# A two-layer transformer: layer 1's gate computed in the norm ahead, ten rows of scores ahead, another order at the group norm

**Trace summary.** How to read it: one execution, slowest core, us unless ns; L and a number is a source line. 1 busy time by engine, 2 the same in 40 slices (tenths; PEclk the granted TensorE clock), 3 DMA queues, 4 the chain that set the end, 5 groups by cost and what they waited for, 6 DMA issues and landing times.

```text
span 197.7 us, 4068 instructions; the slowest of 8 cores (192.7 to 197.7 us)
## 1 busy us (share of the span) xinstructions
PE 181.8 (92%) x1466; PEld 145.0 (73%) x1466; DVE 117.3 (59%) x303; ACT 105.5 (53%) x229; POOL 93.4 (47%) x97
## 2 busy tenths in 40 slices
PE   7898799989999999999999989799969897999992
PEld 2646677655889999999999758566546454879982
DVE  6528887512555764555546549798657467755543
ACT  4217529684145766666664346934637784064440
POOL 8813990299001978888777034491423880000000
PEclk9969999999958999999999999999999999999999
DMA  4999450005200389988898300000000000000001
GB/s 117 248 300 309 152 163 1 3 2 159 83 0 0 99 231 212 275 241 255 262 284 250 81 3 0 0 0 2 4 2 4 1 3 2 0 0 3 0 3 53
DMA packets 9459, 18.84 MB, mean 95 GB/s; under 512 B 1440, under 2 KB 4288, under 8 KB 9440
## 3 DMA queue, kind: packets, MB, share of 16 engines
q1 hardware_dynamic: 9152, 18.24, 32.1%
q10 hardware_dynamic: 288, 0.34, 0.5%
HBM read 18.28 MB, written 0.26 MB: 94 GB/s over the span
## 4 chain that ended last, share of the span: by engine, by line
PE 73%; DVE 12%; ACT 4%; issue 3%; DMA 3%; POOL 1%; SPq 1%; DVEq 0%; ACTq 0%; POOLq 0%
PE ps L772 23%; PE ps L813 10%; PE ps L1121 4%; PE ps L108 4%; PE ps L559 3%; DMA wmod<-in_wmod 3%; PE ps L288 3%; PE ps L151 2%; PE ps L550 2%; PE ps L577 2%; PE ps L523 2%; PE ps L1071 2%; PE ps L1110 2%; PE ps L422 2%; PE ps L247 1%
## 5 line engine op out<-in xcount | busy, mean ns | idle before, releaser
L712 POOL TENSOR_TENSOR w_lo<-w_raw,w_hi 128x768 fp32r<-128x768 f32 x30 | 55.1, 1842 | 33.4 <-ACT w_hi L704 23.9
L772 PE MATMUL ps<-q_rows,w_hi 128*128 128x256 f32 x240 | 46.0, 290 | 0.0
L772 PEld LDWEIGHTS ps<-q_rows,w_hi 128*128 128x128 f32 x240 | 38.7, 198 | 0.4 <-issue 0.4
L772 PE MATMUL ps<-q_rows,w_lo 128*128 128x256 f32 x120 | 34.5, 288 | 0.0
L813 PE MATMUL ps<-w_hi,q_rows 128*128 128x256 f32 x120 | 26.2, 285 | 0.3 <-DVE q_rows L857 0.3
L704 ACT ACTIVATE w_hi<-w_raw 128x768 fp32r<-128x768 f32 x24 | 20.1, 845 | 9.3 <-PE ps L813 8.8
L772 PEld LDWEIGHTS ps<-q_rows,w_lo 128*128 128x128 f32 x120 | 23.7, 198 | 0.0
L108 PE MATMUL ps<-warm 128*128 128x512 bf16 x58 | 20.5, 458 | 1.3 <-DVE warm L1704 1.3
L813 PEld LDWEIGHTS ps<-w_hi,q_rows 128*128 128x128 f32 x120 | 20.6, 191 | 0.5 <-DVE q_rows L857 0.5
L849 DVE TENSOR_TENSOR ps<-probs,ps 128x256 f32<-128x256 f32 x22 | 9.4, 429 | 19.5 <-PE ps L802 19.4
L1376 POOL TENSOR_SCALAR_AFFINE_SELECT probs<-probs 128x256 f32<-128x256 f32 (+1 forms) x24 | 11.6, 490 | 15.4 <-ACT probs L1224 15.2
(11 more groups left out here) (176 smaller groups left out, 356.6 us busy)
## 6 DMA issues: line engine op xcount, KB each, us to landing
w_raw<-in_w_tiles SPq DMA_DIRECT2D x30, 384.0 KB, 4.4
wmod<-in_wmod SPq DMA_DIRECT2D x8, 256.0 KB, 4.9
w_attn<-in_w_attn SPq DMA_DIRECT2D x4, 320.0 KB, 5.6
w_attn<-in_w_attn SPq DMA_DIRECT2D x2, 512.0 KB, 10.1
wmod<-in_wmod SPq DMA_DIRECT2D x1, 1024.0 KB, 10.7
x_tokens<-in_x ACTq DMA_DIRECT2D x1, 256.0 KB, 3.2
w_attn<-in_w_attn SPq DMA_DIRECT2D x1, 256.0 KB, 8.0
q_rows<-max_rows SPq DMA_DIRECT2D x16, 2.0 KB
```

The lines of the kernel that those rows point to most:

```text
L712: g.tensor_tensor(w.lo[t % W_SLOTS][:], w.raw[:, t % RAW_SLOTS, :], w.hi[t % W_SLOTS][:].bitcast(F32), ALU.subtract)\
L772: mm = pe.matmul(c.ps[:, up_bank(n), part * T:(part + 1) * T], a[:, at:at + P], b[:, k, :], start=(first and e == 0), stop=(last and e == ...
```

**Starting point.**

| what | value |
|---|---|
| median of 3 runs | 200.45 us (198.99 to 207.59) |
| profiled execution: its time / its span | 199.84 us / 197.7 us |
| spans of the 8 cores | 192.7 to 197.7 us |
| PE busy | 181.8 us (92%) |
| DVE busy | 117.3 us (59%) |
| ACT busy | 105.5 us (53%) |
| POOL busy | 93.4 us (47%) |
| chain that ended last | PE 73%, DVE 12%, ACT 4%, issue 3%, DMA 3% |

**Task.**

```python
# for each of two layers (x: 256 x 256 a core; c: its condition vector)
# modulation: c_silu @ wmod gives shift, scale and gate for each half of a layer
h = norm(x) * (1 + scale) + shift
# layer 1's attention, 16 heads of two units each, 4 key/value heads
q1, q2, k1, k2 = rope(...)
a1 = softmax(q1 @ k1.T * 0.25 + causal)          # 256 x 256 a head
a2 = softmax(q2 @ k2.T * 0.25 + causal)
out = (a1 - lam * a2) @ v
mean, var = over the 256 tokens and the 32 features of each head
out = (out - mean) * rsqrt(var + 1e-5) * gn_w + gn_b
y = out.reshape(T, 512) * (1 - 0.2) @ Wo
x = x + f(gate) * y                              # the gate is folded into Wo by columns
# f(gate) = sign(gate) * max(|gate|, 0.25)
```

**Patch.** The gate's product and VectorE's four gate steps move from the attention loop to the norm ahead of it (`norm1a`), and the projection that writes the gate's bank waits for them; ten `keep_clock` matmuls there become one and five. Rows run 10 chunks ahead instead of 12. At the group norm, `means(1)` stands before the last set, `variances(0)` and `rstd(0)` one chunk later, `coefficients(0)` after the loop, `coefficients(1)` before `spread(2)`, and `project(1)` before `means(2)`. From set 4 on, ScalarE does `invert` before the chunk's exponentials instead of after them.

```diff
-def norm_vector(v, c, s, wait_x):
+def norm_vector(v, c, s, wait_x, between=None):
...
         v.bn_aggr(c.moments[:, t, :], c.stats[:, t, :]).then_inc(sems.moments_done, 1)
+    if between is not None:
+        between()
...
# qkv_tensor_project
+        if q.gate is not None and bank == q.gate.gate_bank:
+            pe.wait_ge(q.gate.sems.gate_sized, q.gate.i + 1)
...
-ROWS_AHEAD1 = 12
+ROWS_AHEAD1 = 10
-MOMENTS0, AVERAGE0, SPREAD0, VARIANCE0, RSTD0, COEFFICIENTS0 = 18, 19, 19, 20, 21, 22
+MOMENTS0, AVERAGE0, SPREAD0, VARIANCE0, RSTD0 = 18, 19, 19, 21, 22
+BOTH_LOGS_FROM = 4
...
# attention1_tensor: sums
-        if n == 1:
-
-            pe.wait_ge(mo.sems.gate_sized, mo.i + 1)
...
-    gate_tensor(pe, c, mo)
     for m in range(CHUNKS):
...
+    means(1)
     sums(SETS - 1)
     values(SETS - 1)
-    means(1)
     variances(1)
 
     pe.wait_ge(o.exp_done, CHUNKS)
     project(0)
+    project(1)
     means(2)
-    keep_clock(pe, c, 2, 1)
     variances(2)
-    project(1)
     project(2)
     project(3)
...
# attention1_scalar
             log_sums(n)
+            if n >= BOTH_LOGS_FROM:
+                invert(n)
         exps(m)
-        if n is not None:
+        if n is not None and n < BOTH_LOGS_FROM:
             invert(n)
...
# attention1_vector
-        if GATE1_FROM <= m < GATE1_FROM + GATE_STEPS:
-            gate_vector(v, c, mo, m - GATE1_FROM)
...
-        if m == COEFFICIENTS0:
-            coefficients(0)
     moments(1)
+    spread(1)
     scale_set(SETS - 2)
-    spread(1)
+    coefficients(0)
     scale_set(SETS - 1)
     take_group(GROUPS - 1)
     moments(2)
+    coefficients(1)
     spread(2)
-    coefficients(1)
     coefficients(2)
...
# TensorE's program
-            keep_clock(pe, c, 2, 10)
+            keep_clock(pe, c, 2, 1)
+            gate_tensor(pe, c, mo1a)
+            keep_clock(pe, c, 2, 5)
             norm_tensor(pe, c, norm1a)
...
# VectorE's program
-            norm_vector(v, c, norm1a, lambda t: v.wait_ge(moe.sems.x_added, t + 1))
+            norm_vector(v, c, norm1a, lambda t: v.wait_ge(moe.sems.x_added, t + 1), lambda: gate_vector(v, c, mo1a, 0))
+            gate_vector(v, c, mo1a, 1)
             modulation_vector(v, c, mo1a)
             norm_vector_h(v, c, norm1a)
+            gate_vector(v, c, mo1a, 2)
+            gate_vector(v, c, mo1a, 3)
```

More of the change, by code:

```diff
@@ L62 @@
 ROWS_AHEAD0 = 9
-GATE1_FROM = 5
 FILLS = 2 + GROUPS
@@ L1058, in y1_bank, with attention1_tensor @@
     return 4 + t
-def attention1_tensor(pe, c, q, o, mo, next_mo):
+def attention1_tensor(pe, c, q, o, next_mo):
     ps = c.ps
@@ L1265, in attention1_scalar, with attention1_vector @@
     rstd(2)
-def attention1_vector(v, c, o, mo):
+def attention1_vector(v, c, o):
     ps = c.ps
@@ L1488, in program @@
         q0.w_pieces, q1.w_pieces = 1, 4
+        q0.gate, q1.gate = None, mo1a
         q0.v, q0.plain, q0.stacks_count = v0, True, 4
@@ L1585, in _ @@
             pe.wait_ge(bf_done, 2)
-            attention1_tensor(pe, c, q1, o1, mo1a, mo1b)
+            attention1_tensor(pe, c, q1, o1, mo1b)
             keep_clock(pe, c, 2, 4)
@@ L1751, in _ @@
             v.wait_ge(lam_step, 4)
-            attention1_vector(v, c, o1, mo1a)
+            attention1_vector(v, c, o1)
             add_vector(v, c, o1, lambda t: c.ps[:, y1_bank(t), 0:D])
```

**Effect.** The edit cost 3.4% of the run time.

The changed kernel takes 207.6 us (median of 4 runs, 204.82 to 209.23) against 199.94 us (median of 4). The ratio, from the executions of 207.86 and 204.82 us, is 1.0338, 95% interval 1.0276 to 1.0401: slower by 3.4%, where 198.7 us was forecast.

What follows compares the result with a forecast made beforehand. Layer 1's attention was taken as bound mostly by TensorE in program order, plus the norm ahead; gains of 1.0 + 1.2 + 0.5 less 1.6 us lost took 199.8 to 198.7 us, range 196.8 to 200.6.

Steps and rivals of the forecast that it cites:

- the loss from the ten rows: Attention loop: two score rows moved in from the prologue and later turns of maxima lose 2.2 to 3 us, 1.6 net.
- The transfers of the maxima: Attention loop: maxima turned two chunks nearer their use, about 2.3 us of TensorE work between; three uses stall 0.5 to 0.9 us.
- The strongest way to the other side: Attention loop: transfers of maxima exceed 3.2 us behind busy ScalarE, three uses stall over 1.3 us each; kernel takes 201.0 us.
- the moved rows: Two rows of scores going from the prologue into the attention loop, costing about 0.7 us later.
- The prologue: Ahead of the first key chunks: two rows, two clock matmuls and the gate's 0.87 us leave; at most 1 us gain survives.
- The gate out of the loop: Attention loop: VectorE's gate steps leave; the last needed one held the second sums back 1.66 us; 1.2 us gain counted.
- The gate's steps in the norm cost nothing: Norm ahead of the attention: the moved gate steps fall into VectorE's idle time, so no cost.
- The variances one chunk later: Group norm: putting the variances one chunk later takes away a stall of 0.48 us, counted as 0.5.
- the tail even: After the last variances: one projection taken out gains 0.4 us; group 2's coefficients before the last spread cost that again.
- The sum at full clock: Whole kernel: 1.0 + 1.2 + 0.5 us gained, 1.6 lost net, so about 1.1 us faster.

**Why the prediction was wrong.**

The forecast was 198.7 us with a range of 196.8 to 200.6; the kernel takes 207.6 us.

**The main cause, and the step that failed: TensorE's waits were counted only at their length, and the clock was given no term at all.** In the changed kernel TensorE idles 1.9 us ahead of the key chunk that needs the last maxima (key chunk 18), and 0.62 and 0.51 us at the end of the group norm. On most cores its clock then falls to half: for 3.4 us behind the first (4 of 8 cores), for 10.2 us from the last projection into the MLP (5 of 8). Half of these 13.6 us, 6.8 us, is lost on a core that has both, and the slowest of eight cores is the time. The number that shows it: with the 1.9 us filled by eight matmuls on a constant tile, the wait itself left in full, no core lost its clock in the attention or behind it and the kernel took 201.2 us. With the rows twelve chunks ahead again, which brings the wait back to the 0.44 us of the kernel before, it took 197.7 us.

**The second step that failed: the loss from the ten rows, put at 1.6 us net.** At full clock it is 3.75 us, measured from the first row chunk to the modulation behind the attention (45.02 us, against 41.27 with twelve rows), and nothing of it is hidden: from the sixth sums to the modulation both take 13.1 us. The kernel would have come out at the upper end of the range or just over it by this alone: the 201.2 us with the wait filled have this loss and no loss of clock there. The clock is the rest, some 6 of the 7.7 us between 199.9 and 207.6.

The Trainium skill's page "TensorE: Matmul & The Clock Gate" (The HAM clock gate; HAM oscillation — how this bites in real kernels) says that TensorE's clock is halved when it has idled. It tells of a kernel that falls into this at every wait for a DMA between groups of matmuls, and it says that the number of slow matmuls at a kernel's start varies from run to run. The traces agree in this: 1.2 instead of 2.4 GHz behind a wait for a transfer, and not each time. They go further in one point: the waits in the page's example are longer than the 1.9 us that were enough here on 17 of 28 cores.

**How sure the two parts are.** Over all profiled kernels with the 1.9 us wait unfilled, 17 of 28 cores fell to half clock right behind it; without that wait, or with it filled, none of 32. With the new order of the group norm unfilled, 8 of 32 cores fell at the last projection; with the old order, or with the gaps filled, none of 28. (Cores that ran at 0.81 throughout the attention are not counted.) Filling the last gaps alone brought 202.3 us, the old order at the group norm alone 203.3 us (one run). The fall at the group norm is not a matter of idle length alone: the old order idles 0.29, 0.50, 0.49 and 0.26 us there (core 6 of the kernel before) and kept its clock behind them on 20 of 20 cores. Whether the new place of the gaps or the clock matmul that was taken out with it makes the difference was not tested apart.

The wait also seems to make the later loss likelier: 5 of 8 profiled cores with it, 0, 1 and 2 of 8 without. The mean clocks of all executions point the same way. In the four of the changed kernel, 18 of 32 cores have a mean of 0.958 or less, which the kernels that had only the first stretch reach on none. With twelve rows, with the wait filled or with earlier turns, 7 of 120 cores have 0.966 or less, which the long stretch and the short fall at the start give together (0.964 on both profiled cores with the earlier turns that have the two). One core of the changed kernel had the later loss without the earlier one, so the first stretch isn't needed for it; how the wait acts on it stays open. Open too: the kernel before with ten rows and nothing else had the wait but kept its clock on the four cores that can be judged, where the kernels with the gate's new place lost it on 17 of 24.

**Point by point.**
- *The transfers of the maxima: three uses stall 0.5 to 0.9 us each.* Right for the first two (0.54 and 0.65 us), wrong for the third, the key chunk of the last pair: 1.9 us, where it had waited 0.45 us before. From turn to use it took 3.7 us and not 2.8 to 3.2 (the turn, 0.6 us behind an exponential, the copy, then two transfers whose issues start 0.6 us apart, the second 1.63 us from there to landing), and TensorE had only 1.8 us of work to cover it and not 2.3. In the kernel before, two key chunks more stood between this turn and its use, and the rows had run out there too. The strongest way to the other side had the condition right, over 3.2 us behind a busy ScalarE, but had it at all three uses and had no clock in its 201.0 us. The prediction's own terms also add up to more than it says: three stalls of 0.9 and 0.7 us for the moved rows are 3.4 us, not 3.
- *The prologue: at most 1 us of its gain survives, and 1.0 us in the sum.* Nearly nothing did. From the first row chunk to the first sums it was 11.61 us before and 11.53 after; the first two key chunks wait for the transfers of their maxima (1.2 and 0.4 us).
- *The gate out of the loop: 1.2 us.* Too small by itself: with twelve rows ahead, the way between the first sums and the second is 1.7 us shorter. In the changed kernel it is 1.0 us shorter, since one of the stalls (0.54 us) lies on it, so being near 1.2 there is chance.
- *The gate's steps in the norm cost nothing.* Right: from the start of the two last additions of the layer before to the first row chunk 16.0 us in both kernels.
- *The variances one chunk later, 0.5 us; the tail even.* The wait for the first variances fell from 0.48 to 0.25 us, half of what was counted. From the sixth sums to the modulation 13.43 us became 13.05. Small, and in the right direction. What was not seen is that the new order puts a gap ahead of the last projection, where three projections had run back to back, and that with it the clock falls on some cores.
- *The sum at full clock: 1.1 us faster.* It was 1.6 us slower (43.45 to 45.02 us from the first row chunk to the modulation): 3.75 us lost by the ten rows, 2.2 us gained by the gate's move and the new order, as the 41.27 us with twelve rows show. Of the loss, 1.5 us is the growth of the wait at key chunk 18 and 1.2 us the two other stalls. With the turns of the maxima two chunks earlier and still ten rows, the path takes 41.55 us: it is the lead of the transfers that costs, and the moved rows cost 0.3 us.

**What to carry to other kernels.**

A wait of TensorE has two prices: its length, and a stretch at half clock behind it that only some cores pay, but the slowest core sets the time; look at the granted clock of every core before reading any stage. When a software pipeline is made shallower, follow each handed-over value from its producer through every engine and transfer to its use, at the last iteration above all, where the work that used to hide it has run out. If a gap can't be closed, cheap matmuls in it can keep the clock, as they did here in both places; if only the number of stages ahead was to be cut, move the hand-over earlier instead.

**What the runs showed of the hardware.**

An idle spot of 1.9 us was followed by 3.4 us at half clock on 17 of 28 cores, and idle spots of 0.18, 0.62 and 0.51 us within 3 us at the end of the attention by 7 to 10 us at half clock on 8 of 32, although TensorE was busy without a gap for most of those 10 us (6.00 of 6.00 us in the stretch from 174 to 180). The same program with the same waits kept its clock on other cores of the same execution. Idle spots of 0.29, 0.50, 0.49 and 0.26 us within 4 us, in the old order with a clock matmul between the last two, were followed by no fall on any of the 20 cores with this order.
